# Edge stage of a graph network: the one-hot comparison's number and the scans' intermediate results in PSUM

**Profiler page.** One profiled execution on the slowest core, in us unless ns is written; L12 is line 12 of the kernel. 1 busy time (PEld: TensorE's weight loads), 2 busy tenths in 40 slices (PEclk: granted clock), 3 DMA queues, 4 the chain that ended last, 5 costly groups with the idle time before them and its releaser, 6 DMA issues. The chain is left out here.

```text
span 3738.0 us, 63640 instructions
## 1 busy us (share of the span) xinstructions
PE 2157.0 (58%) x12612; PEld 1822.0 (49%) x12612; DVE 2030.0 (54%) x5057; ACT 1831.1 (49%) x6727; POOL 2037.8 (55%) x2064
## 2 busy tenths in 40 slices
PE   2657536666665665556466616666566666566456
PEld 1544325555555555555344415555555555555434
DVE  6676435555555555556355516555555555555376
ACT  0026425555555555556455504555555555555554
POOL 4315656566665665554255465566566656666066
PEclk7569857777777777777677757777767777777655
DMA  4428644444444444443455534444444444444411
GB/s 108 84 112 325 257 119 147 138 140 139 138 138 134 136 136 136 144 137 104 136 201 204 216 116 141 139 140 141 137 139 138 139 137 139 138 143 140 125 47 34
DMA packets 427377, 529.02 MB, mean 142 GB/s; under 512 B 71241, under 2 KB 342155, under 8 KB 414612
## 3 DMA queue, kind: packets, MB, share of 16 engines
q0 software_dynamic: 102144, 327.28, 27.6%
q1 hardware_dynamic: 293720, 183.50, 16.9%
q10 hardware_dynamic: 31248, 15.75, 1.6%
HBM read 393.41 MB, written 150.71 MB: 146 GB/s over the span
## 5 line engine op out<-in xcount | busy, mean ns | idle before, releaser
L1267 POOL DMA_INDIRECT g_rows<-node_kv,g_ids x1568 | 1562.6, 997 | 1007.1 <-issue 447.5
L1498 PE MATMUL g_ps_sum<-g_hot,g_rows 128*128 128x128 f32 x3136 | 614.2, 354 | 558.6 <-ACT acc L1437 333.8
L1498 PEld LDWEIGHTS g_ps_sum<-g_hot,g_rows 128*128 128x128 f32 x3136 | 544.6, 259 | 617.6 <-ACT acc L1437 365.6
L1437 ACT ACTIVATE acc<-acc,g_gained,g_scale x1568 | 606.1, 387 | 426.7 <-issue 410.9
L1517 PE MATMUL g_ps_q<-g_qw,g_hot_t 128*128 128x128 f32 x3136 | 647.4, 379 | 97.5 <-issue 41.2
L1517 PEld LDWEIGHTS g_ps_q<-g_qw,g_hot_t 128*128 128x128 f32 x3136 | 592.9, 285 | 113.5 <-issue 45.9
L1301 DVE TENSOR_TENSOR g_rows<-g_rows,g_ps_q 128x512 f32<-128x512 f32 x448 | 275.4, 615 | 617.6 <-remote 419.0
L1428 ACT ACTIVATE g_gained<-g_ps_sum,g_scale 128x1 f32<-128x1 f32 x1568 | 387.2, 247 | 344.1 <-issue 301.9
L1432 ACT ACTIVATE acc<-g_ps_sum 128x127 f32 x1568 | 418.3, 267 | 112.2 <-issue 101.9
L1506 PE MATMUL g_ps_hot<-ident,g_hot_t 128*128 128x128 f32 x1568 | 321.7, 334 | 110.7 <-issue 73.3
L1442 ACT ACTIVATE g_hot<-g_ps_hot 128x512 f32<-128x512 f32 x448 | 234.8, 525 | 206.5 <-remote 130.2
(11 more groups left out here) (249 smaller groups left out, 3253.3 us busy)
## 6 DMA issues: line engine op xcount, KB each, us to landing
g_qw<-node_q SPq DMA_DIRECT2D x1568, 64.0 KB
g_rank_row<-edge_rank SPq DMA_DIRECT2D x114, 448.0 KB
g_rows<-node_kv,g_ids POOLq DMA_INDIRECT x1568
node_h<-n_norm SPq DMA_DIRECT2D x112, 64.0 KB
n_h<-node_h ACTq DMA_DIRECT2D x14, 512.0 KB, 7.3
node_agg<-n_agg SPq DMA_DIRECT2D x24, 256.0 KB, 3.0
node_rows<-node_x SPq DMA_DIRECT2D x2, 1792.0 KB
node_q<-l_blank_q SPq DMA_DIRECT2D x1, 3200.0 KB
```

The source lines that it names most:

```text
L1267: g_.indirect_dma_start(out=rows[j][:, g, :], out_offset=None, in_=scratch["kv"][:, :], in_offset=bass.IndirectOffsetOnAxis(ap=ids[half][: ...
L1437: a.activation(at, at, ACT.Identity, scale=scale[j % 2][:, 0, g:g + 1], bias=gained[g % 2][:, :]).then_inc(s["joined"], 1)
L1498: ins = t.matmul(ps_sum[k % 2][:, g % FOUR, :], rows[j][:, g, D:2 * D], hot[j][:, g, :], start=True, stop=True)
```

**Old kernel.**

| what | value |
|---|---|
| time, median of 3 (range) | 3749.43 us (3748.12 to 3774.15) |
| profiled execution: own time / span | 3739.81 / 3738.0 us |
| mean granted TensorE clock | 0.709 |
| TensorE matmuls busy | 2157.0 us (58%) |
| VectorE busy | 2030.0 us (54%) |
| ScalarE busy | 1831.1 us (49%) |
| GpSimd busy | 2037.8 us (55%) |

**Reference program.**

```python
def gt_layer(x, src, dst, ntype, etype, Wk, Wq, Wv, Wa, pri, Watt, Wmsg, skip, g, b):
    ...
    kw = rel_apply(k_j, etype, Watt)
    a = (kw * q_i).sum(-1) * pri[:, etype].T / SQRT_D
    amax = jax.ops.segment_max(a, dst, num_segments=n)
    ex = jnp.exp(a - amax[dst])
    den = jax.ops.segment_sum(ex, dst, num_segments=n)
    alpha = ex / (den[dst] + 1e-16)
    m = rel_apply(v_j, etype, Wmsg)
    agg = jax.ops.segment_sum(alpha[..., None] * m, dst, num_segments=n)
    ...
for l in range(L):
    emb = gt_layer(emb, src, dst, ntype, etype, Wk[l], Wq[l], Wv[l], Wa[l], pri[l], Watt[l], Wmsg[l], skip[l], ln_g[l], ln_b[l])
return emb @ Wff + bff
```

**Modification.** The partition's number is copied once per layer into a column of a PSUM bank, and the one-hot comparison becomes a tensor-tensor operation that reads this column repeated over all 1792 elements, in place of a tensor-scalar operation with a per-partition scalar in SBUF. The results of the forward scans (`fwd`, `upto`) and the reciprocal (`inverse`) move from SBUF to the same PSUM bank. TensorE's product of the ends, which writes to this bank, now waits for `alpha` as well.

```diff
-        fwd, top, shifted, exp_t, upto, total, alpha = (sb(n, [GH, P]) for n in ("fwd", "top", "shifted", "exp_t", "upto", "total", "alpha"))
+        top, shifted, exp_t, total, alpha = (sb(n, [GH, P]) for n in ("top", "shifted", "exp_t", "total", "alpha"))
...
         score_t, ends_ps = ps_a[0:GH, 0:P], ps_a[0:H, P:P + 4 * G]
+        fwd, upto, number_ps = ps_a[0:GH, 2 * P:3 * P], ps_a[0:GH, 3 * P:4 * P], ps_a[:, 2 * P - 1:2 * P]
+        inverse = fwd
...
-                    v.tensor_scalar(hot_t[u][:, :, :].rearrange("p g e -> p (g e)"), rank_row[u][:, :], c["number"][:, 0:1], None,
+                    v.tensor_tensor(hot_t[u][:, :, :].rearrange("p g e -> p (g e)"), rank_row[u][:, :], number_ps.to_broadcast([P, G * P]),
                                     ALU.is_equal).then_inc(s["hot_t"], 1)
...
-                    v.reciprocal(upto[:, :], total[:, :]).then_inc(s["chain"], 1)
+                    v.reciprocal(inverse[:, :], total[:, :]).then_inc(s["chain"], 1)
                     dve.wait_ge(s["chain"], b * CHAIN + 5)
-                    v.tensor_tensor(alpha[:, :], exp_t[:, :], upto[:, :], ALU.mult).then_inc(s["alpha"], 1)
+                    v.tensor_tensor(alpha[:, :], exp_t[:, :], inverse[:, :], ALU.mult).then_inc(s["alpha"], 1)
...
+                v.tensor_copy(number_ps, c["number"][:, :]).then_inc(s["zeroed"], 1)
+                dve.wait_ge(s["zeroed"], 4)
                 one_hot(0, 0, 1)
-                dve.wait_ge(s["zeroed"], 3)
...
                         pe.wait_ge(s["ends"], 2 * mid[0] + 2)
+                        pe.wait_ge(s["alpha"], mid[0] + 1)
                         t.matmul(ends_ps, c["head_of_row"][:, :], ends[:, :, :].rearrange("p a g -> p (a g)"), start=True, stop=True).then_inc(s["ends_ps"], 1)
-                        pe.wait_ge(s["alpha"], mid[0] + 1)
                         t.transpose(alpha_ps, alpha[:, :], c["ident"][0:GH, 0:GH]).then_inc(s["alpha_ps"], 1)
```

More of the change, by code:

```diff
@@ L1424, in means @@
                         if early(b, 1) and g == 0:
-                            act.wait_ge(s["zeroed"], 3)
+                            act.wait_ge(s["zeroed"], 4)
                         if not (early(b, 1) and g < 2):
```

**Outcome.** New time over old: 1.018, so slower.

The changed kernel takes 3828.82 us (median of 10 runs, 3801.22 to 3850.19) beside 3761.74 us for the kernel before in the same comparison: a ratio of 1.018, with a 95% interval from 1.0145 to 1.0215. It is 67 us slower.

The account below looks back on a forecast made before the run. The prediction took the loop between ScalarE and TensorE to set the edge stage's pace, with VectorE's added 95 us and GpSimd's removed 89 us mostly off the path: 3749 + 6 = 3755 us, range 3685 to 3825 us.

Parts of the forecast that it names:

- the comparison grow from 1156 to 2007 ns: VectorE's one-hot comparison in the edge stage: 851 ns more with its number in PSUM, times 112 batches = 95 us.
- the gathers fall from 997 to about 940 ns and 89 us leave GpSimd: GpSimd's gathers in the edge stage: without the disturbance, 57 ns less for each of 1568, 89 us.
- the freed 89 us turn into longer waits for the sums: GpSimd in the edge stage: its 89 us become waiting for TensorE's sums, for which it already waited 2.46 us in one stretch.
- Neither lies mainly on the path that sets the end: Edge stage: neither VectorE's added 95 us nor GpSimd's removed 89 us mainly sets the end; 6 us in all stay.
- mostly waits for nothing but its own issue: ScalarE's update of the accumulator in the edge stage: 410.9 us of waiting for its own issue.
- VectorE's longer comparison fit into waits: Edge stage: 0.85 us more per batch fit into VectorE's 5.5 us of waiting and TensorE's 3.0 us for ScalarE.
- Its case for slower: Edge stage: the comparison, ahead of the shares, delays TensorE's sums in full, 3749 + 95 = 3844 us; slower by over 1%: 0.28.
- the scans in PSUM and the later product of the ends: Edge stage: slightly longer scans and the later product cost an estimated 0.05 us per batch, 6 us in all.

**Why the prediction was wrong.**

The forecast was 3755 us, with a range of 3685 to 3825 us; the kernel took 3828.82 us. The main cause: the comparison with its number in SBUF held up GpSimd's gathers near the start of each batch, about 0.7 us in a batch, and the kernel was faster for it. The new form doesn't, and that is the loss of 67 us. With the new comparison alone the kernel took 1.0174 times the time before, and with the whole change but the old comparison 1.0027. With the comparison nearly left out, so that nothing was held up, it took 1.0232, although VectorE had 0.92 us less to do per batch. With the old comparison put in front of the new one it took 0.9939, although VectorE had 1.16 us more to do per batch than after the change. With as much added time that holds nothing up it took 1.0183. With a pause of 0.755 us that GpSimd made itself ahead of the third gather of each batch it took 1.008.

Point by point:

- The prediction had the comparison grow from 1156 to 2007 ns. It measured 2015 ns. Right.
- It had the gathers fall from 997 to about 940 ns and 89 us leave GpSimd. They fell to 947 ns, 77.8 us in all. Right. The page "SBUF — State Buffer" of the Trainium skill, section "Who interferes with whom", has `tensor_scalar` among the operations of VectorE that can lock GpSimd out of a shared port, and a `tensor_tensor` with at most one SBUF input among those that don't. The trace agrees: a mean gather took 997 ns with the first form of the comparison and 949 ns where only the comparison had its number in PSUM.
- It had the freed 89 us turn into longer waits for the sums. That happened too: GpSimd's waiting ahead of the gathers rose from 1007.1 to 1122.2 us.
- The step that failed is "Neither lies mainly on the path that sets the end", for the gathers' part: the sum has the end of the disturbance at nothing. The prediction asked what a gather gains by being undisturbed, and found nothing, as GpSimd waits anyway. It didn't ask what the disturbance had given to the others. Taken away almost alone, with the comparison nearly left out, it cost 2.3%, and with the new comparison 1.7%. ScalarE's line for the accumulator, of which the prediction noted that it "mostly waits for nothing but its own issue", was the place to look. These waits, with the two lines that go with them, rose from 883.0 to 948.3 us.
- It had VectorE's longer comparison fit into waits. That held: 1.21 us more per batch, ahead of the shares and in the form that holds nothing up, left the ratio at 1.0183, with an interval of 0.8% to either side.
- Its case for slower, 3844 us because the comparison delays the shares in front of TensorE's sums, came within 15 us of the time, but that was luck, as the mechanism was another. In the kernel before, moving the comparison out of the way of the shares cost 1.9%.
- For the scans in PSUM and the later product of the ends it allowed 6 us. With these alone the kernel took 1.0027 times the time before (0.9999 to 1.0055), some 10 us that are not clear of noise. The wait that the page shows ahead of that product, 428.6 us there beside 213.2 us before, is a wait off the path.

How the hold helps ScalarE is seen in the trace, but its steps were not each tested. The trace also records the engines' register operations (with them, here, the operations on semaphores), which the page doesn't count; ScalarE needs several for each tile, for its addresses and the values it waits for. Over 48 batches of the first layer after the change, 4092 of them took 35 ns in the median, but 391 took over 500 ns, 712 ns in the median, which makes 280 us. They are not just waits for another engine: of the 1836 that wait for no semaphore, 176 are as slow. Sorted by how many gathers began in the 4 us before:

| gathers begun in the 4 us before | register operations of ScalarE | over 500 ns |
|---|---|---|
| 0 or 1 | 1491 | 0 |
| 2 | 1210 | 44 |
| 3 | 1266 | 282 |
| 4 | 125 | 65 |

So ScalarE gets on while gathers are sparse and is often held while they are dense, and TensorE's sums wait for ScalarE, and GpSimd for the sums. After the change the gathers run evenly and without a gap right behind the start of the step. Where GpSimd paused itself by 755 ns per batch, there were 327 slow operations in the same 48 batches, 232 us in all, and with the old comparison in front of the new one, the kernel with the lowest ratio, 295 and 210 us. With the comparison nearly left out there were 399 (282 us), with added time that holds nothing up 392 (277 us).

What stays open: the slow operations of the kernel before sum to 276 us in 48 batches, hardly less than the 280 us after. So the hold in its old form doesn't make the stalls rarer; that it moves them to where less waits for them is a guess, and by which waits this becomes 0.64 us per batch wasn't followed to the end. The pause on GpSimd itself, one block ahead of the third gather, gave back 1.0 of the 1.8%, and why not all of it wasn't tried. Nor was it tried why a hold is worth nothing behind the messages: there the gathers still took 980 ns, and the kernel took 1.0193 times the time before. TensorE's mean granted clock fell too, from 0.709 to 0.679 in the profiled executions; one matmul of the sums took 354 ns in both, but no run varies the clock by itself, so its share in the loss is not known.

**What to carry to other kernels.**

An interference that a profile shows isn't always a cost: before taking it away, ask which engine gets through while the other is held up. Here a useless write of 0.75 us per batch on an engine that waits anyway made the changed kernel 1% faster. When a change makes an engine slower and the kernel slower, leave that engine's work out altogether once: if the kernel stays slow, the engine's time was never the reason.

**What the runs showed of the hardware.**

- Register and semaphore operations of ScalarE stalled while indirect gathers of GpSimd ran densely: 0 of 1491 took over 500 ns with at most one gather begun in the 4 us before, 347 of 1391 with three or four, some 0.7 us each. SyncE's did too (152 of 1694 over 500 ns). VectorE's and TensorE's did not: in the same 48 batches none of VectorE's 1291 took over 111 ns and none of TensorE's 576 over 73 ns. In ScalarE's lines of the page this shows only as idle time ended by "issue".
- A comparison of VectorE in tensor-scalar form holds up gathers of GpSimd beside it (1506 ns on average for the gathers that overlap one, 954 ns for the others), and the same comparison with its number in PSUM doesn't (948 and 947 ns).
